# Edge-softmax attention of a GNN: the running sums' factor goes to PSUM in an instruction of its own

**Profiler page.** The page is one execution under the profiler, slowest core; times in us unless marked ns, Lnnn a source line. Parts: engine busy times, 40 slices in busy tenths (PEclk is TensorE's granted clock), DMA queues, the critical chain, the costliest instruction groups (busy, mean ns, idle before and its releaser), DMA issues. The chain is left out here.

```text
span 6226.2 us, 55884 instructions
## 1 busy us (share of the span) xinstructions
PE 2870.9 (46%) x11892; PEld 1764.9 (28%) x11892; DVE 3963.1 (64%) x7151; ACT 1389.0 (22%) x3014; POOL 4533.0 (73%) x4040
## 2 busy tenths in 40 slices
PE   0766667667661110101017781001233345539998
PEld 0444444444441010101015550000111122224444
DVE  7988888888887555555537774554444333238886
ACT  1443343343341000000000000100111111115555
POOL 0777777777776888888867766776767577778883
PEclk9999999999999999999999999999999999999999
DMA  5222222222222222222210102222222122245552
GB/s 220 64 53 52 49 53 52 49 53 52 49 53 55 36 28 35 28 35 28 35 8 16 17 16 27 36 31 26 35 36 36 25 36 36 38 125 153 160 150 84
DMA packets 443730, 337.73 MB, mean 54 GB/s; under 512 B 291024, under 2 KB 397761, under 8 KB 443039
## 3 DMA queue, kind: packets, MB, share of 16 engines
q0 software_dynamic: 178432, 81.58, 13.0%
q1 hardware_dynamic: 211192, 232.33, 11.7%
q10 hardware_dynamic: 54054, 23.29, 1.3%
HBM read 190.56 MB, written 152.56 MB: 55 GB/s over the span
## 5 line engine op out<-in xcount | busy, mean ns | idle before, releaser
L613 PE MATMUL p_w<-att_ef,att_w 17*128 17x512 f32 x784 | 704.2, 1075 | 382.9 <-DMA att_ef<-in_ef_t 249.0
L827 POOL DMA_INDIRECT l_nodes<-ms_total,ms_to x392 | 615.3, 1570 | 133.2 <-issue 121.5
L560 POOL DMA_INDIRECT att_xsr<-x_and_h,att_xsi x392 | 429.2, 1095 | 266.0 <-DMA att_xsi<-in_src_s 147.1
L578 POOL DMA_INDIRECT att_nodes<-att_rows,att_end x392 | 491.6, 1254 | 127.1 <-issue 125.4
L858 PE MATMUL p_ms<-one_only,ms_same_before 128*128 128x49 bf16 x392 | 85.5, 218 | 1073.7 <-DVE ms_same_before L947 1073.7
L569 POOL DMA_INDIRECT att_xdr<-in_x,att_xdi x392 | 477.3, 1218 | 119.5 <-issue 119.2
L1254 POOL DMA_INDIRECT g_rows<-t3a_rows,g_idx x392 | 398.4, 1016 | 175.9 <-issue 121.2
L1612 POOL DMA_INDIRECT final_nodes<-fs_rows,end_f x392 | 419.3, 1070 | 119.5 <-issue 119.5
L812 POOL DMA_INDIRECT ms_a<-att_nodes,ms_idx x392 | 401.9, 1025 | 138.1 <-issue 104.6
L1254 POOL DMA_INDIRECT g_rows<-t3b_rows,g_idx x392 | 402.4, 1027 | 135.9 <-issue 125.5
L1254 POOL DMA_INDIRECT gf_rows<-t_rows,gf_idx x392 | 390.2, 995 | 133.8 <-issue 124.9
(11 more groups left out here) (335 smaller groups left out, 7842.9 us busy)
## 6 DMA issues: line engine op xcount, KB each, us to landing
final_nodes<-att_zeros SPq DMA_DIRECT2D x98, 512.0 KB, 2.7
ng_f<-final_nodes SPq DMA_DIRECT2D x56, 896.0 KB, 6.4
ms_srow<-in_src_rows SPq DMA_DIRECT2D x28, 896.0 KB
x_and_h<-ft_row ACTq DMA_DIRECT2D x14, 896.0 KB, 3.6
att_pen<-pen_row SPq DMA_DIRECT2D x98, 128.0 KB, 3.2
t3c_rows<-g_row SPq DMA_DIRECT2D x28, 448.0 KB
fs_rows<-t3c_rows POOLq DMA_DIRECT2D x28, 448.0 KB, 5.6
ft_x<-in_x SPq DMA_DIRECT2D x14, 448.0 KB
```

Of the source, the lines that this page charges most:

```text
L560: nc.gpsimd.indirect_dma_start(out=xs_rows[:, k, t, :], out_offset=None, in_=d["xh"][:, :], in_offset=bass.IndirectOffsetOnAxis(ap=xs_idx[ ...
L578: nc.gpsimd.indirect_dma_start(out=d["a0"][:, :], out_offset=bass.IndirectOffsetOnAxis(ap=end_idx[:, k, t:t + 1], axis=0), in_=rows[:, k, ...
L613: mm = nc.tensor.matmul(p_w[u][:, q, :], weights[:, (2 * q + u) * P:(2 * q + u + 1) * P], ef[:, k, :], start=True, stop=True)
L827: nc.gpsimd.indirect_dma_start(out=d["a1"][:, :], out_offset=bass.IndirectOffsetOnAxis(ap=to_idx[:, g, t:t + 1], axis=0), in_=total[:, g, ...
```

**Timings so far.**

- time before, median of 3 runs: 6228.9 us (6217.71 to 6233.73)
- profiled execution: 6227.99 us, span 6226.2 us
- busy over the span: PE / DVE / ACT / POOL: 46% / 64% / 22% / 73%
- busy in the 500 us from 1000 to 1500 us (attention): PE / DVE / ACT / POOL: 344.18 / 436.16 / 193.30 / 398.08 us

**Computes.**

```python
w_m = (efeat @ W_msg + b_msg).reshape(E, in_f, -1)
w_a = (efeat @ W_attn + b_attn).reshape(E, in_f, -1)
h_src = feat[src][:, :, None]
e1 = w_m * h_src
e2 = w_a * h_src
seg_max = jax.ops.segment_max(e2, dst, num_segments=N)
ex = jnp.exp(e2 - seg_max[dst])
denom = jax.ops.segment_sum(ex, dst, num_segments=N)
attn = ex / denom[dst]
ft = jax.ops.segment_sum(e1 * attn, dst, num_segments=N)
return ft.sum(axis=1)
```

**Modification.** The exponentials of a half become two instructions: the new term goes to an SBUF tile, and the factor goes to a PSUM bank of its own, from which both scans read it. VectorE waits for the first before its product and for the second before its scan. The PSUM bank for this comes from the turned source features, whose two halves now share one bank, so that the second half is turned once the first has been copied out.

```diff
-    arg, ab = sb("att_arg", [P, 2, 2, W]), sb("att_ab", [P, 2, 2, W])
+    arg, ex = sb("att_arg", [P, 2, 2, W]), sb("att_ex", [P, 2, W])
...
-    p_hb, p_w = [ps(f"p_hb{u}", [P, W]) for u in range(2)], [ps(f"p_w{u}", [P, 2, W]) for u in range(2)]
+    p_hb, p_w = ps("p_hb", [P, W]), [ps(f"p_w{u}", [P, 2, W]) for u in range(2)]
+    p_keep = [ps(f"p_keep{u}", [P, W]) for u in range(2)]
...
-                    since(pe, hb_in, 2 * c + u - 1)
+                    since(pe, hb_in, 2 * c + u)
                     for t in range(C):
-                        mm = nc.tensor.transpose(p_hb[u][:, t * P:(t + 1) * P], hs[:, k, t, u * P:(u + 1) * P],
+                        mm = nc.tensor.transpose(p_hb[:, t * P:(t + 1) * P], hs[:, k, t, u * P:(u + 1) * P],
...
-                nc.scalar.copy(hb[:, u], p_hb[u][:]).then_inc(hb_in, 1)
+                nc.scalar.copy(hb[:, u], p_hb[:]).then_inc(hb_in, 1)
...
-                nc.scalar.activation(ab[:, u], arg[:, u], ACT.Exp).then_inc(exp_done, 1)
+                nc.scalar.activation(ex[:, u], arg[:, u, 1], ACT.Exp).then_inc(exp_done, 1)
+                nc.scalar.activation(p_keep[u][:], arg[:, u, 0], ACT.Exp).then_inc(exp_done, 1)
...
-                    v.wait_ge(exp_done, 2 * c + u + 1)
-                    tt(part[:, u], mxv[:, u, 2], ab[:, u, 1], ALU.mult).then_inc(part_in, 1)
-                    scan(den[:, u, k], ab[:, u, 0], ab[:, u, 1], den[:, u, 1 - k, W - 1:W],
+                    v.wait_ge(exp_done, 4 * c + 2 * u + 1)
+                    tt(part[:, u], mxv[:, u, 2], ex[:, u], ALU.mult).then_inc(part_in, 1)
+                    v.wait_ge(exp_done, 4 * c + 2 * u + 2)
+                    scan(den[:, u, k], p_keep[u][:], ex[:, u], den[:, u, 1 - k, W - 1:W],
                          ALU.mult, ALU.add).then_inc(den_in, 1)
                     v.wait_ge(part_in, 2 * c + u + 1)
-                    st.did(scan(num[:, u, k], ab[:, u, 0], part[:, u], num[:, u, 1 - k, W - 1:W], ALU.mult, ALU.add))
+                    st.did(scan(num[:, u, k], p_keep[u][:], part[:, u], num[:, u, 1 - k, W - 1:W], ALU.mult, ALU.add))
```

**Forecast.** GpSimd was taken to bound the attention stage, still at about 16.9 us a group after the change; 98 groups at 1.03 us save 101 us, taken as 110 us with the earlier exponential: 6120 us, between 6070 and 6190 us.

**Outcome.** Run time went down by 1.3%.

The kernel after takes 6146.99 us (median of 4 runs, 6145.86 to 6149.27), beside 6229.69 us before (6217.71 to 6233.73). The ratio is 0.9873, with a 95% interval of 0.9859 to 0.9888: 82.7 us or 1.3% faster. The profiled execution's span is 6145.5 us, beside 6226.2 us before.

A forecast was written before the change was run, and what follows sets the result against it.

The forecast's parts named there:

- GpSimd sets the pace: Attention stage: GpSimd's busy and issue time fill the stretch, 17.96 us a group; VectorE could run at about 16.1 us.
- A scan that reads PSUM doesn't hold GpSimd up: Denominator and numerator scans: with their factor in PSUM, the 2.00 us scatter should fall to about 0.97 us.
- 1.03 us a group removed: GpSimd's scatter behind the numerator scan: 2.00 us falls to about 0.97 us, saving 101 us over 98 groups.
- The waits behind the products, subtractions and running maxima stay: GpSimd's waits behind VectorE's other instructions with two SBUF operands were taken as unchanged by the change.
- Slightly more, 9 us, for the earlier exponential: ScalarE's exponential that the products need comes earlier, so the saving was taken as 110 us instead of 101 us.
- The shared bank is free: The spread's wait for its only bank lands on ScalarE and TensorE, which idle for much of each group.
- The other side: Moved GpSimd starts wait longer in remaining two-SBUF instructions, say 0.4 us more a group net: 6270 us; slower 0.05.

**Why the prediction held its direction and missed part of the size.**

The main cause of the gain: VectorE's scans with both inputs in SBUF made GpSimd's indirect DMAs wait, GpSimd set the pace of the attention stage, and with the factor in PSUM those waits are gone. With nothing but the factor's tile moved back from PSUM to SBUF, the kernel took 6227.6 us; with it in PSUM it took 6146.99 us, beside 6229.69 us before. GpSimd's waiting, what its DMAs lasted beyond 0.95 us, fell from 2.79 to 1.89 us per group of 512 edges, and the stage became 75.5 us shorter.

- **GpSimd sets the pace: held.** The prediction read this from GpSimd's busy and issue time, which filled the stretch shown. After the change it is still so: the gap before a scatter is 0.305 us, as before. By their mean times between 500 and 1600 us of the execution, the twelve DMAs of a group became 0.84 us shorter. Over 98 groups that would be 82 us, beside 75.5 us measured between the stage's first and last scatter, as the groups outside this stretch gained less.
- **A scan that reads PSUM doesn't hold GpSimd up: held.** Between 500 and 1400 us, 100 GpSimd instructions started during numerator scans before the change: the 34 that started 0.06 to 0.07 us into one took 1.97 to 2.00 us each, and the others, in the scan's first 0.02 or last 0.12 us, didn't wait. After it 105 started during these scans, 78 of them 0.05 to 0.66 us in, and none took over 1.02 us. The Trainium skill, SBUF — State Buffer, section Who interferes with whom, says that a VectorE instruction with two SBUF inputs contends with a GpSimd instruction that reads SBUF, while one with at most one SBUF input, outside the two-port modes, doesn't. The trace agrees: 2.00 us for the scatter beside the scan with two SBUF inputs, 1.00 us beside the same scan with one.
- **1.03 us a group removed: nearly the right sum, from the wrong parts.** The prediction took one 2.00 us scatter for every group. It occurs in 34 of 50 groups, which is 0.70 us a group; the denominator scans, which the sum put at nothing, held GpSimd for another 0.30 us. That the two come to 1.00 us is luck.
- **"The waits behind the products, subtractions and running maxima stay": the term that failed.** Behind the running maxima GpSimd's waiting rose from 0.19 to 0.52 us a group, behind the products it fell from 0.58 to 0.35 us; only the subtraction's 1.01 us stayed. Together they give back 0.33 - 0.23 = 0.10 us, and GpSimd's waiting fell by 0.90 us. Its DMAs became 0.84 us a group shorter in all, since some grew by less than the 0.1 us from which a wait was counted. 0.84 in place of 1.03 us is 19 us over 98 groups, most of what separates the 110 us forecast from the 82.7 us measured. Beside the kernel that has the factor back in SBUF and is otherwise the same, the two parts are larger: 1.23 us behind the scans are gone, and 0.33 us of it comes back elsewhere, nearly all behind the running maxima. With the factor in PSUM for one of the two halves of the features alone this give-back was nearly everything: the kernel took 6220.07 us with the second half's and 6221.26 us with the first half's, beside 6228.47 us, since the freed starts ran into the scans and maxima that still read SBUF twice.
- **Slightly more, 9 us, for the earlier exponential: wrong.** With the exponential split and the rest as before, the kernel took 6226.48 us, beside 6228.47 us before. The profile puts VectorE's wait before its product down to ScalarE, but ScalarE itself waits 559.4 us in 1100 us for GpSimd's source gathers, whose features it spreads ahead of the exponentials. The wait is slack that GpSimd's pace leaves VectorE; starting VectorE earlier buys nothing.
- **The shared bank is free: held, as far as tested.** Two kernels with the factor in SBUF that differ in the bank alone took 6226.48 us with two banks and 6227.6 us with one, although ScalarE waits 73.5 us in 1100 us for the second half of the turned features in the latter. With the factor in PSUM no run has two banks; there the trace shows each copied half ready at least 3.61 us before VectorE multiplies it.
- **The other side.** The prediction's way to a slower kernel was that moved starts meet the remaining two-SBUF instructions and wait longer there. That happened behind the running maxima (0.33 us a group more) and took part of the gain, or nearly all of it with one half alone, but in no run more than what was freed.

The traces show in part why the starts settle where they do. VectorE's first product of a group began 3.67 to 3.90 us after the end of the last of GpSimd's four source gathers before the change and 3.26 to 3.90 us after it, so every group sets the two engines against each other anew. The split exponential alone brought the median from 3.77 to 3.35 us and left GpSimd's waiting at 2.77 us a group beside 2.79 us: moving the starts shifted waits from the products to the scans and removed hardly any. Why that came out even, and which starts meet which instruction, stays open.

**What to carry to other kernels.**

Where GpSimd issues indirect DMAs back to back, look at their durations beside what VectorE does at each start: two levels of duration, with the long ones ending a fixed time (here some 0.8 us) after a VectorE instruction with two SBUF inputs, are waiting that another operand's place can remove. Price it as what goes minus what moves: as long as other such instructions stand close by, freed starts run into them, so free all of a neighbourhood at once and expect half measures to give little, as the two halves did here. Where a wait is put down to one engine, look what that engine waited for in its turn. A shorter chain on an engine that has slack, here VectorE and ScalarE, was worth nothing by itself.

**What the runs showed of the hardware that wasn't expected.**

- Freeing the scans of one half gave 8.4 or 7.2 us, freeing both 82.7 us: these waits don't add up by instruction.
- The second subtraction holds a GpSimd DMA for 1.01 us a group in all six kernels measured; each time a DMA starts just after it (50 waits in 50 groups before, 52 in 52.5 after).
- The exponential of 128 x 512 takes 577 ns into PSUM (in the kernel after) and 613 ns into SBUF (in the run with the factor back in SBUF).
